# The first eight state channels of sequence 0 scanned inside the front of a hybrid RWKV, Mamba and FFN kernel

## The chip, the cores and the metric

One core of a Trainium2 chip runs the whole program in one launch. The metric is the device time of an execution in microseconds. The kernel before was timed three times; one more execution was taken with the hardware profiler, and all rows in this document are from that one.

## What is computed

The reference takes `x` of 4 sequences x 512 steps x 128 channels, in float32, through one layer: an RWKV time-mix (a running-maximum scan over time), an RWKV channel-mix, a gated FFN with int8-valued weights, a Mamba block with 256 inner channels, and the same gated FFN once more. The part that this change touches is Mamba's scan, with 16 states s for each inner channel d:

```python
dt = softplus(dbc[..., :DT_RANK] @ dt_proj_w + dt_proj_b)
Bm = dbc[..., DT_RANK:DT_RANK + D_STATE]
Cm = dbc[..., DT_RANK + D_STATE:]
A = -exp(A_log)
def step(h, inp):
    u_t, dt_t, b_t, c_t = inp
    h = exp(dt_t[..., None] * A) * h + (dt_t * u_t)[..., None] * b_t[:, None, :]
    y = einsum('bds,bs->bd', h, c_t)
    return (h, y)
...
y = ys + xc * D_skip
y = y * silu(z)
return y @ out_proj_w
```

`u` is `xc`, the input after a causal convolution with 4 taps and a SiLU.

## The kernel before, in words

Channels lie on the 128 partitions and time on the free axis. Each of the 4 sequences (`q`) has its own tiles: `X`, `U`, `H`, `XI`, `XC`, `SZ`, `DT`, `DU`, eight scratch tiles in `SCR`, and two PSUM banks `PS[q]` (halves `PA[q]`, `PB[q]`). The five engines have one instruction stream each, in a fixed order, with semaphores between them.

**The front** takes all four sequences through the first half of the layer, up to Mamba's inputs. On PE, ACT, DVE and POOL its order is a table of (step, sequence) pairs, written out by hand, one for each engine. For a sequence the last steps are: `normalise4` and `fourth_norm` (a layer norm; 6 DVE instructions `normalise`, line 885), `begin_conv` (ACT), `convolve` (line 1029: 6 SCALAR_TENSOR_TENSOR of 128x512 that read `XI` and `XC`, both in SBUF, line 1036), `conv_silu`, `x_projection` (rows of dt, B and C), `take_low`, `take_bc` and `take_stack` (ACT), `first_rest` and `second_rest` (DVE, lines 1043 and 1047: the B rows split in bfloat16 parts), the dt product, and `softplus` (ACT, line 756), which makes `DT[q]`. SP stores each sequence's B and C rows to DRAM (`bc_rows`).

**The loop** runs over 64 units n = 16 g + s, state s of sequence g. For each unit:

- ACT makes the decays, exp(dt A_s), as two instructions of 128x511 into one of two PSUM pairs `decay_ring` (`unit`, line 808).
- PE spreads row s of B over all partitions into PSUM (`spread`, line 500), and DVE multiplies it with `DU[g]` = dt u (`drive`, line 1093). For every fourth unit POOL makes that drive instead, in two halves, from a B row that SP has loaded over all partitions (`drive_apart`, line 1260).
- DVE scans along time (`scan`, line 1105, one TENSOR_TENSOR_SCAN of 128x1024: decays from PSUM, drives from SBUF).
- POOL multiplies the state with the C row that SP has loaded over all partitions (`weigh`, line 1245), and PE adds that term to the sequence's sum in PSUM (`total`, line 513, behind `begin_total`, line 507, which puts `xc` times `D_skip` there).

States are in a ring of 4 tiles, so a scan waits for the product of the unit 4 before. Between units stand the layer's other parts for the sequence before: `gate_y`, `add_mamba`, the second FFN, and `drive_input` on POOL (`DU` of the next sequence). The loop's first DVE instruction waits until all four `DT` are made (`dt_made`).

## Time and profile before

| what | us |
|---|---|
| runs of the kernel | 413.42, 414.15, 414.60 |
| their median | 414.15 |
| the profiled execution | 414.05 |
| its span, from the first to the last instruction | 412.30 |
| busy in the span: PE, DVE, ACT, POOL | 334.5, 336.3, 230.5, 255.6 |
| mean granted TensorE clock, share of full speed | 0.958 |

The span is cut into 40 slices of 10.3 us each. The front takes the first 16 of them, the loop ends in slice 37, and the tail of the last sequence takes the rest. In the view by slices a digit is the busy share of a slice in tenths; in the view by stretch the busy time of each engine stands with the number of its instructions behind it; in a timeline each row has start, duration, engine, line, operation, tiles written and read, and in brackets the idle time ahead of it with what ended it.

### The profile page before, as it was taken

To read this page: it belongs to the slowest core of one execution; us is meant where nothing else is said; L and a number is where in the kernel's file an instruction comes from. 1 tells how busy PE (TensorE), PEld (TensorE's weight loads), DVE (VectorE), ACT (ScalarE), POOL (GpSimd) and SP (SyncE) were. 2 spreads that over 40 slices of the span, in tenths; PEclk is the share of its full clock that TensorE was granted. 3 is DMA by queue.
4 is the path that set the end of the run, shared out by engine and by line. 5 is a ranking of instruction groups with operands and counts; after the bars stand their busy time and mean duration, and the time that the engine had idled before them with its cause. 6 is when DMAs were issued, how large, how long until landed. Compare 5 with 4: busy or idle time off the path is not lost.

```text
span 412.3 us, 3844 instructions
## 1 busy us (share of the span) xinstructions
PE 334.5 (81%) x1144; PEld 169.3 (41%) x1144; DVE 336.3 (82%) x503; ACT 230.5 (56%) x353; POOL 255.6 (62%) x186
## 2 busy tenths in 40 slices
PE   0899699999999998396667877788689987799865
PEld 0345467776646532032222332233325333254533
DVE  6799976675766594699999999989999999997412
ACT  2899479547571688645444445467445585254221
POOL 4454743522013100389999979999989999799010
PEclk9999899999999997579999989999999999999969
DMA  8200000000000000533323332233312533221000
GB/s 269 85 1 0 2 0 1 2 2 0 0 8 1 0 0 21 153 102 103 110 68 127 120 110 68 85 110 114 109 62 97 143 107 106 74 76 51 2 25 25
DMA packets 17559, 26.17 MB, mean 63 GB/s; under 512 B 1786, under 2 KB 6403, under 8 KB 17539
## 3 DMA queue, kind: packets, MB, share of 16 engines
q1 hardware_dynamic: 16194, 24.79, 19.2%
q10 hardware_dynamic: 1344, 1.14, 0.9%
q8 instruction: 9, 0.15, 0.2%
q14 instruction: 12, 0.09, 0.1%
HBM read 24.61 MB, written 1.31 MB: 63 GB/s over the span
## 4 chain that ended last, share of the span: by engine, by line
PE 35%; DVE 27%; issue 13%; ACT 11%; POOL 10%; DMA 2%; ACTq 0%; DVEq 0%; POOLq 0%
DVE SCR L1105 14%; DVE SCR L1093 7%; PE PS L299 7%; PE PS L292 7%; ACT PS L808 4%; POOL SCR L1245 4%; POOL XI L1245 2%; PE PS L388 2%; DMA ffn_int<-in_ffn_dram 2%; PE PS L513 2%; POOL SCR L1260 2%; PE PS L479 2%; PE PS L383 2%; PE PS L346 1%; PE PS L484 1%
## 5 line engine op out<-in xcount | busy, mean ns | idle before, releaser
L1105 DVE TENSOR_TENSOR_SCAN SCR<-PS,SCR 128x1024 f32<-128x1024 f32 x64 | 144.9, 2279 | 1.2 <-POOL SCR L1260 1.2
L808 ACT ACTIVATE PS<-DT,nega 128x511 f32<-128x511 f32 x128 | 83.0, 681 | 92.8 <-DVE SCR L1105 92.4
L1245 POOL TENSOR_TENSOR SCR<-SCR,PP 128x1024 f32<-128x1024 f32 x44 | 103.6, 2365 | 10.9 <-DVE SCR L1105 10.9
L513 PE MATMUL PS<-SCR,eye 128*128 128x512 f32 x176 | 85.6, 610 | 7.9 <-POOL SCR L1245 7.7
L1093 DVE TENSOR_TENSOR SCR<-DU,PS 128x1024 f32<-128x1024 f32 x48 | 57.5, 1198 | 1.3 <-PE PS L500 1.3
L1260 POOL TENSOR_TENSOR SCR<-DU,XI 128x512 f32<-128x512 f32 x32 | 40.9, 1280 | 26.4 <-DMA XI<-bc_rows 26.4
L513 PEld LDWEIGHTS PS<-SCR,eye 128*128 128x128 f32 x176 | 33.3, 195 | 41.2 <-issue 26.1
L1245 POOL TENSOR_TENSOR XI<-SCR,PP 128x1024 f32<-128x1024 f32 x20 | 47.4, 2377 | 2.5 <-DVE SCR L1105 2.5
L1164 POOL TENSOR_SCALAR rstd<-moments 128x4 f32<-128x4 f32 x20 | 4.5, 224 | 68.0 <-DVE moments L881 67.2
L500 PE MATMUL PS<-H,sel 128*128 128x512 bf16 x48 | 19.4, 405 | 32.7 <-DVE SCR L1093 31.2
L513 PE MATMUL PS<-XI,eye 128*128 128x512 f32 x80 | 37.8, 595 | 1.2 <-POOL XI L1245 1.2
L500 PEld LDWEIGHTS PS<-H,sel 128*128 128x128 bf16 x48 | 4.6, 97 | 62.5 <-DVE SCR L1093 59.4
L1170 POOL TENSOR_TENSOR rstd<-rstd,power 128x4 f32<-128x4 f32 (+1 forms) x20 | 25.8, 1290 | 1.7
L299 PEld LDWEIGHTS PS<-ffn,SCR 128*128 128x128 f32 x192 | 22.3, 192 | 4.9 <-DVE SCR L1056 3.1
L299 PE MATMUL PS<-ffn,SCR 128*128 128x128 f32 x192 | 23.1, 277 | 1.0 <-DVE SCR L1056 0.9
L286 PE MATMUL PS<-eye,SCR 128*128 128x128 f32 x64 | 10.4, 295 | 13.8 <-DVE SCR L893 13.8
L513 PEld LDWEIGHTS PS<-XI,eye 128*128 128x128 f32 x80 | 15.0, 191 | 14.8 <-issue 11.3
L1056 DVE TENSOR_TENSOR SCR<-PS,SCR 128x512 f32<-128x512 f32 x12 | 8.0, 677 | 15.1 <-PE PS L484 15.1
L1036 DVE SCALAR_TENSOR_TENSOR XC<-XI,vec,XC 128x512 f32<-128x512 f32 x24 | 16.8, 748 | 1.0 <-ACT XC L724 0.7
L877 DVE BATCH_NORM_STATS2 stats<-X 128x6 f32<-128x128 f32 x64 | 13.9, 280 | 3.3 <-DMA X<-in_x_dram 2.8
L286 PEld LDWEIGHTS PS<-eye,SCR 128*128 128x128 f32 x64 | 8.0, 151 | 20.3 <-issue 13.6
L893 DVE TENSOR_SCALAR SCR<-X,moments,rstd 128x128 f32<-128x128 f32 x48 | 14.1, 357 | 2.5 <-POOL rstd L1170 2.5
(148 smaller groups left out, 581.7 us busy)
## 6 DMA issues: line engine op xcount, KB each, us to landing
PP<-bc_rows SPq DMA_DIRECT2D x64, 256.0 KB, 3.1
XI<-bc_rows SPq DMA_DIRECT2D x16, 256.0 KB, 3.2
out_dram<-X SPq DMA_DIRECT2D x4, 256.0 KB, 3.0
ffn_int<-in_ffn_dram ACTq DMA_DIRECT2D x1, 576.0 KB, 8.1
X<-in_x_dram SPq DMA_DIRECT2D x2, 256.0 KB, 3.7
X<-in_x_dram ACTq DMA_DIRECT2D x2, 256.0 KB, 5.7
sel<-in_sel_dram SPq DMA_DIRECT2D x1, 512.0 KB
att<-in_att_dram SPq DMA_DIRECT2D x1, 256.0 KB, 6.3
```

The source lines that it names most:

```text
L286: last = nc.tensor.transpose(blocks(first_bank[k == 5][q])[:, n, :], blocks(src)[:, n, :], ident)
L292: last = mm(dst, w, src, start=(start and j == 0), stop=(j == len(terms) - 1), skip_group_check=True)
L299: last = mm(blocks(dst)[:, n, :], blocks(src)[:, n, :], w, start=(j == 0), stop=(j == len(srcs) - 1), skip_group_check=True)
L500: mm(bank_b, sel[:, s, :], ST[g], start=True, stop=True).then_inc(b_spread, 1)
L513: last = mm(bank_y[:, h, :], ident, term_ring[n % TERMS][:, h, :], start=False, stop=(n % NS == NS - 1), skip_group_check=True)
L808: last = activation(decay_ring[n % 2][:, h, 1:T], DT[g][:, h, 1:T], ACT.Exp, scale=nega[:, NS * h + s:NS * h + s + 1])
L1036: last = ve.scalar_tensor_tensor(out=XC[q][:, h, :], in0=XI[q][:, h, tap:tap + T], scalar=v(CONVW + TAPS * h + tap), in1=XC[q][:, h, :], o ...
L1093: ve.tensor_tensor(drive_ring[r], DU[n // NS][:], bank_b.unsqueeze(1).to_broadcast([P, DH, T]), ALU.mult).then_inc(driven, 1)
L1105: ve.tensor_tensor_scan(flat(state_ring[r]), flat(decay_ring[r % 2]), flat(drive_ring[r]), 0.0, ALU.mult, ALU.add).then_inc(scanned, 1)
L1170: gp.tensor_tensor(rstd[q][:, 0:m, :], rstd[q][:, 0:m, :], power[:, 0:m, :], ALU.pow).then_inc(rstd_made[k], 1)
L1245: gp.tensor_tensor(term_ring[n % TERMS], state_ring[r], c_ring[r].unsqueeze(1).to_broadcast([P, DH, T]), ALU.mult).then_inc(weighed, 1)
L1260: made = gp.tensor_tensor(drive_ring[APART][:, h, :], DU[g][:, h, :], b_ring[i % 2], ALU.mult)
```

## The change

Units 0 to 7 (states 0 to 7 of sequence 0) leave the loop, which now begins at unit 8. They are scanned in the front, behind sequence 0's softplus, with other resources: the decays go to `PS[0]`, one pair of banks and not a ring (`early_decay`, ACT); POOL makes all eight drives, whole, from B rows that SP loads (`early_drive_product`); the scan is on DVE (`early_scan`); POOL makes the products with C (`early_weigh`), the first three into `DU[1]` to `DU[3]`, and adds the other five to those three (`early_add`), so that PE adds three sums and not eight terms (`early_total`). The tables of the front on all four engines are rewritten, also ahead of sequence 0's softplus. SP loads the 8 B rows and 8 C rows before it stores the rows of sequences 1 to 3. Five semaphores of DVE become one that counts (`vector_part`).

```diff
+EARLY = 8
+ACCS = 3
...
+def drive_number(n):
+    return APART * ((n - EARLY) // RING) + n % RING
+def row_number(i):
+    return EARLY + i - EARLY // RING
+def summed(n):
+    return n - EARLY + 1 + ACCS
...
+        early_drive, early_state = [tiles(0, 0), tiles(0, 2)], [tiles(0, 4), tiles(0, 6)]
+        early_decay_pair, early_sum = PS[0], [DU[q][:] for q in range(1, 1 + ACCS)]
...
+                if k >= 2:
+                    sp.wait_ge(driven_apart, k - 1)
+                sp.dma_start(b_ring[k % 2], bc_rows[g][s:s + 1, :].to_broadcast([P, T])).then_inc(b_loaded[k % 2], 16)
+            def load_c(n):
                 g, s = divmod(n, NS)
                 if n >= RING:
                     sp.wait_ge(weighed, n - RING + 1)
                 sp.dma_start(c_ring[n % RING], bc_rows[g][NS + s:NS + s + 1, :].to_broadcast([P, T])).then_inc(c_loaded[n % RING], 16)
+            store_rows(0)
+            sp.wait_ge(conv_done, 1)
+            sp.wait_ge(bc_stored[0], 16)
+            sp.wait_ge(out_diff, B)
+            sp.wait_ge(kept_diff, B)
+            sp.wait_ge(added_diff, B)
+            for n in range(EARLY):
+                load_row(n, 0, n)
+                load_c(n)
+            for q in QS[1:]:
+                store_rows(q)
+            load_b(EARLY // RING)
+            for n in range(EARLY, NS * B):
+                load_c(n)
                 if n % RING == 0 and n + RING < NS * B:
                     load_b(n // RING + 1)
...
+            def early_total(k):
+                pe.wait_ge(weighed, EARLY)
+                pe.wait_ge(added_early, EARLY - ACCS)
+                for h in range(DH):
+                    last = mm(bank_y[:, h, :], ident, early_sum[k][:, h, :], start=False, stop=False, skip_group_check=True)
+                last.then_inc(y_summed, 1)
             def total(n):
...
+            spread(EARLY)
+            for n in range(EARLY, NS * B):
                 g, s = divmod(n, NS)
                 ahead = n + 2 if n % RING == APART - 1 else n + 1
                 if n % RING < APART and ahead < NS * B:
                     spread(ahead)
-                if s == LAG:
+                if n == EARLY:
+                    pe.wait_ge(scanned, EARLY)
+                if s == (LAG if g else EARLY):
                     begin_total(g)
-                if n >= LAG:
+                if n < EARLY + ACCS:
+                    early_total(n - EARLY)
+                if n >= EARLY + LAG:
                     total(n - LAG)
...
+            def early_decay(n):
+                act.wait_ge(scalars_set, 3)
+                act.wait_ge(dt_made, 1)
+                act.wait_ge(zeros_early, 1)
+                if n >= 1:
+                    act.wait_ge(scanned, n)
+                for h in range(DH):
+                    last = activation(early_decay_pair[:, h, 1:T], DT[0][:, h, 1:T], ACT.Exp,
+                                      scale=nega[:, NS * h + n:NS * h + n + 1])
+                last.then_inc(decayed, 1)
...
+                    (begin_conv, 0), (second_positive, 3), (silu2, 1), (second_squares, 3), (keep_gate, 0),
+                    (channel_tanh, 3), (third_norm, 2), (conv_silu, 0), (skip_weights, 3), (take_low, 0),
+                    (take_bc, 0), (silu0, 2), (take_stack, 0), (second_part, 0), (silu1, 2), (softplus, 0),
+                    (silu2, 2), (third_norm, 3), (early_decay, 0), (silu0, 3), (early_decay, 1), (silu1, 3),
+                    (silu2, 3), (early_decay, 2), (fourth_norm, 1), (early_decay, 3), (begin_conv, 1),
+                    (fourth_norm, 2), (early_decay, 4), (keep_gate, 1), (begin_conv, 2), (conv_silu, 1),
+                    (early_decay, 5), (take_stack, 1), (take_low, 1), (keep_gate, 2), (conv_silu, 2),
+                    (second_part, 1), (fourth_norm, 3), (take_bc, 1), (early_decay, 6), (begin_conv, 3), (take_bc, 2),
+                    (early_decay, 7), (take_stack, 2), (keep_gate, 3), (take_low, 2), (conv_silu, 3),
+                    (second_part, 2), (softplus, 1), (take_low, 3), (take_stack, 3), (take_bc, 3), (softplus, 2),
                     (second_part, 3), (softplus, 3)):
                 step(unit)
...
+            def part_made(last, key):
+                last.then_inc(vector_part, 1)
+                parts[key] = next(part_turn)
...
                 ve.tensor_tensor(DU[q][:], DT[q][:], XC[q][:], ALU.mult).then_inc(du_first, 1)
+                ve.memset(early_decay_pair[:, :, 0:1], 0.0).then_inc(zeros_early, 1)
+            def early_scan(n):
+                dve.wait_ge(driven_apart, n + 1)
+                dve.wait_ge(decayed, n + 1)
+                if 2 <= n < 2 + ACCS:
+                    dve.wait_ge(weighed, n - 1)
+                elif n >= 2 + ACCS:
+                    dve.wait_ge(added_early, n - 1 - ACCS)
+                ve.tensor_tensor_scan(flat(early_state[n % 2]), flat(early_decay_pair), flat(early_drive[n % 2]), 0.0,
+                                      ALU.mult, ALU.add).then_inc(scanned, 1)
...
+                    (third_stats, 2), (hidden1, 1), (normalise3, 2), (convolve, 0), (add_channels, 3),
+                    (third_stats, 3), (first_rest, 0), (hidden0, 2), (normalise3, 3), (second_rest, 0), (hidden1, 2),
+                    (first_drive_input, 0), (hidden2, 1), (hidden2, 2), (add_first_ffn, 1), (early_scan, 0),
+                    (fourth_stats, 1), (add_first_ffn, 2), (hidden0, 3), (fourth_stats, 2), (early_scan, 1),
+                    (hidden1, 3), (normalise4, 1), (hidden2, 3), (early_scan, 2), (normalise4, 2), (add_first_ffn, 3),
+                    (fourth_stats, 3), (early_scan, 3), (convolve, 1), (early_scan, 4), (convolve, 2),
+                    (first_rest, 1), (normalise4, 3), (early_scan, 5), (second_rest, 1), (early_scan, 6),
+                    (convolve, 3), (first_rest, 2), (early_scan, 7), (second_rest, 2), (first_rest, 3),
+                    (second_rest, 3)):
...
+            for n in range(EARLY, NS * B):
                 g, s = divmod(n, NS)
                 if g >= 1 and s == 0:
                     dve.wait_ge(du_made, g)
                 if n % RING != APART:
                     drive(n)
-                if n >= 1:
+                if n > EARLY:
                     scan(n - 1)
                 if g >= 1 and s == LAG - 1:
...
+            def early_drive_product(n):
+                pool.wait_ge(du_first, 1)
+                pool.wait_ge(b_loaded[n % 2], 16 * (n // 2 + 1))
+                if n >= 2:
+                    pool.wait_ge(scanned, n - 1)
+                gp.tensor_tensor(early_drive[n % 2], DU[0][:], b_ring[n % 2].unsqueeze(1).to_broadcast([P, DH, T]),
+                                 ALU.mult).then_inc(driven_apart, 1)
+            def early_weigh(n):
+                pool.wait_ge(scanned, n + 1)
+                pool.wait_ge(c_loaded[n % RING], 16 * (n // RING + 1))
+                dst = early_sum[n] if n < ACCS else early_state[n % 2]
+                gp.tensor_tensor(dst, early_state[n % 2], c_ring[n % RING].unsqueeze(1).to_broadcast([P, DH, T]),
+                                 ALU.mult).then_inc(weighed, 1)
+            def early_add(n):
+                pool.wait_ge(weighed, n + 1)
+                if n >= 2 * ACCS:
+                    pool.wait_ge(added_early, n - 2 * ACCS + 1)
+                gp.tensor_tensor(early_sum[n % ACCS], early_sum[n % ACCS], early_state[n % 2], ALU.add).then_inc(added_early, 1)
...
+                    (second_difference, 1), (kept_part, 3), (root3, 0), (add_streams, 2), (root2, 2), (set_ones, 2),
+                    (root3, 1), (second_difference, 2), (add_streams, 3), (root2, 3), (set_ones, 3), (root4, 0),
+                    (second_difference, 3), (root3, 2), (root3, 3), (early_drive_product, 0),
+                    (early_drive_product, 1), (early_weigh, 0), (root4, 1), (early_drive_product, 2), (root4, 2),
+                    (early_drive_product, 3), (early_weigh, 1), (early_drive_product, 4), (early_weigh, 2),
+                    (early_drive_product, 5), (early_weigh, 3), (root4, 3), (early_drive_product, 6), (early_add, 3),
+                    (early_weigh, 4), (early_add, 4), (early_weigh, 5), (early_drive_product, 7), (early_weigh, 6),
+                    (early_add, 5), (early_add, 6), (early_weigh, 7), (early_add, 7)):
                 step(unit)
...
+                    pool.wait_ge(y_summed, 1)
                 made = gp.tensor_tensor(DU[q][:, h, :], DT[q][:, h, :], XC[q][:, h, :], ALU.mult)
                 if h == DH - 1:
```

In the diff "..." stands for what is left out. What the tables do is seen in the order of the instructions on an engine. The lines of the changed kernel have other numbers: 1131 is the early scan, 1103 the convolution, 1113 and 1117 the two splits, 953, 954 and 958 `normalise`, 1176 and 1188 the loop's drive and scan; on POOL 1295, 1303 and 1310 are early drive, product and sum, and 1247 to 1253 the three instructions of a root; on PE 532, 539, 546 and 553 are spread, begin, early sum and total.

DVE at the end of the front, before, from the last normalising group to the loop's second drive:

```order
L888 TENSOR_SCALAR factor<-rstd 128x4
L889 SCALAR_TENSOR_TENSOR shift<-moments,rstd 128x4
L893 TENSOR_SCALAR SCR<-X,moments,rstd 128x128 x4
L1036 SCALAR_TENSOR_TENSOR XC<-XI,vec,XC 128x512 x18
L1043 TENSOR_TENSOR SCR<-PS,H 64x512
L1047 TENSOR_TENSOR H<-SCR,H 32x512
L1043 TENSOR_TENSOR SCR<-PS,H 64x512
L1047 TENSOR_TENSOR H<-SCR,H 32x512
L1043 TENSOR_TENSOR SCR<-PS,H 64x512
L1047 TENSOR_TENSOR H<-SCR,H 32x512
L1126 MEMSET PS 128x2 x2
L1093 TENSOR_TENSOR SCR<-DU,PS 128x1024 x2
```

And the same place in the changed kernel, from early scan 3 to the split of sequence 2:

```order
L1131 SCALAR_TENSOR_TENSOR SCR<-PS,SCR 128x1024
L1103 SCALAR_TENSOR_TENSOR XC<-XI,vec,XC 128x512 x6
L1131 SCALAR_TENSOR_TENSOR SCR<-PS,SCR 128x1024
L1103 SCALAR_TENSOR_TENSOR XC<-XI,vec,XC 128x512 x6
L1113 TENSOR_TENSOR SCR<-PS,H 64x512
L953 TENSOR_SCALAR factor<-rstd 128x4
L954 SCALAR_TENSOR_TENSOR shift<-moments,rstd 128x4
L958 TENSOR_SCALAR SCR<-X,moments,rstd 128x128 x4
L1131 SCALAR_TENSOR_TENSOR SCR<-PS,SCR 128x1024
L1117 TENSOR_TENSOR H<-SCR,H 32x512
L1131 SCALAR_TENSOR_TENSOR SCR<-PS,SCR 128x1024
L1103 SCALAR_TENSOR_TENSOR XC<-XI,vec,XC 128x512 x6
```

The 18 steps of three convolutions stood in one row; now early scans 3, 4 and 6 stand ahead of a convolution each, and scan 5 between them (the order list names a scan by its operands' form). Scan 7 stands behind the split's first part that follows.

POOL at the same place, before: the last two roots of the front and then the loop's first drive and products.

```order
L1164 TENSOR_SCALAR rstd<-moments 128x4
L1166 TENSOR_SCALAR rstd<-moments 128x4
L1170 TENSOR_TENSOR rstd<-rstd,power 128x8
L1164 TENSOR_SCALAR rstd<-moments 128x4
L1166 TENSOR_SCALAR rstd<-moments 128x4
L1170 TENSOR_TENSOR rstd<-rstd,power 128x8
L1260 TENSOR_TENSOR SCR<-DU,XI 128x512 x2
L1245 TENSOR_TENSOR SCR<-SCR,PP 128x1024 x4
```

Now, from the last root (of sequence 3) on, which stands behind six drives and four products:

```order
L1247 TENSOR_SCALAR rstd<-moments 128x4
L1249 TENSOR_SCALAR rstd<-moments 128x4
L1253 TENSOR_TENSOR rstd<-rstd,power 128x8
L1295 TENSOR_TENSOR SCR<-DU,XI 128x1024
L1310 TENSOR_TENSOR DU<-DU,SCR 128x1024
L1303 TENSOR_TENSOR SCR<-SCR,PP 128x1024
L1310 TENSOR_TENSOR DU<-DU,SCR 128x1024
L1303 TENSOR_TENSOR SCR<-SCR,PP 128x1024
L1295 TENSOR_TENSOR SCR<-DU,XI 128x1024
L1303 TENSOR_TENSOR SCR<-SCR,PP 128x1024
L1310 TENSOR_TENSOR DU<-DU,SCR 128x1024 x2
```

Between the front's roots and the loop there was nothing on POOL; 21 instructions of 128x1024 stand there now, in the order drive 0, drive 1, product 0, root 1, drive 2, root 2, drive 3, product 1, drive 4, product 2, drive 5, product 3, root 3, drive 6, sum 3, product 4, sum 4, product 5, drive 7, product 6, sums 5 and 6, product 7, sum 7.

PE at the start of the loop in the changed kernel (before, four spreads stood ahead of the begin):

```order
L532 MATMUL PS<-H,sel 128x512 x2
L539 MATMUL PS<-XC,fkw 128x512 x2
L546 MATMUL PS<-DU,eye 128x512 x2
L532 MATMUL PS<-H,sel 128x512
L546 MATMUL PS<-DU,eye 128x512 x2
L532 MATMUL PS<-H,sel 128x512
```

The begin of sequence 0's sum and the first early sum stand ahead of the third spread.

## Rows read from the trace of the kernel before

**Rows 1.** The page's 40 slices: DVE, POOL and the granted TensorE clock.
```profile
DVE  6799976675766594699999999989999999997412
POOL 4454743522013100389999979999989999799010
...
PEclk9999899999999997579999989999999999999969
```
**Rows 2.** Busy time by stretch: PE, PEld, DVE, ACT, POOL, then clock and DMA.
```profile
118.00:168.00 50.00, 45.10 (x155) 22.07 (x153) 30.55 (x75) 31.56 (x42) 6.20 (x10) 0.91 0.07 18
168.00:196.00 28.00, 17.86 (x36) 6.64 (x36) 26.59 (x18) 15.54 (x26) 22.02 (x12) 0.79 0.37 109
196.00:392.00 196.00, 156.37 (x465) 70.44 (x465) 186.70 (x148) 97.87 (x153) 178.06 (x103) 0.99 0.29 91
```
**Rows 3.** Timeline of DVE: the loop's start, and the scans of units 0 and 8.
```profile
168.13 0.07 DVE L1126 MEMSET PS<- 128x2 f32 x2 [1.76 <-ACT DT L756]
...
171.84 2.28 DVE L1105 TENSOR_TENSOR_SCAN SCR<-PS,SCR 128x1024 f32<-128x1024 f32 x1
...
196.08 2.28 DVE L1105 TENSOR_TENSOR_SCAN SCR<-PS,SCR 128x1024 f32<-128x1024 f32 x1
```
**Rows 4.** Timelines of ACT and DVE: first and last softplus, sequence 0's drive input.
```profile
117.69 1.02 ACT L756 ACTIVATE DT<-PS 128x1024 f32<-128x1024 f32 x1 [0.77 <-PE PS L419]
...
118.75 1.23 DVE L1051 TENSOR_TENSOR DU<-DT,XC 128x1024 f32<-128x1024 f32 x1 [0.94 <-ACT DT L756]
...
167.03 1.02 ACT L756 ACTIVATE DT<-PS 128x1024 f32<-128x1024 f32 x1 [1.38 <-PE PS L419]
```
**Rows 5.** The page's costliest groups: POOL's product, and the root's first instruction.
```profile
L1245 POOL TENSOR_TENSOR SCR<-SCR,PP 128x1024 f32<-128x1024 f32 x44 | 103.6, 2365 | 10.9 <-DVE SCR L1105 10.9
...
L1164 POOL TENSOR_SCALAR rstd<-moments 128x4 f32<-128x4 f32 x20 | 4.5, 224 | 68.0 <-DVE moments L881 67.2
```
**Rows 6.** Groups by line and form, 100 to 171 us: busy us, mean ns, idle before.
```profile
L1036 DVE SCALAR_TENSOR_TENSOR XC<-XI,vec,XC 128x512 f32<-128x512 f32 x24 | 16.8, 748 | 1.0 <-ACT XC L724 0.7
...
L893 DVE TENSOR_SCALAR SCR<-X,moments,rstd 128x128 f32<-128x128 f32 x20 | 5.6, 342 | 1.4 <-POOL rstd L1170 1.4
...
L808 ACT ACTIVATE PS<-DT,nega 128x511 f32<-128x511 f32 x3 | 1.9, 678 | 0.0
...
L808 ACT ACT_TABLE_LOAD x1 | 1.3, 1283 | 0.2 <-DVE PS L1126 0.2
```
**Rows 7.** DMA issues by line: size and time to landing.
```profile
XI<-bc_rows SPq DMA_DIRECT2D x16, 256.0 KB, 3.2
```
**Rows 8.** Timelines of POOL and DVE in the front, at three places.
```profile
24.67 1.27 POOL L1191 TENSOR_TENSOR SCR<-SCR 128x512 f32<-128x512 f32 x1 [2.21 <-ACT SCR L638]
24.83 1.66 DVE L951 TENSOR_TENSOR XI<-SCR,XI 128x512 f32<-128x512 f32 x1
...
43.93 1.10 POOL L1196 TENSOR_TENSOR SCR<-SCR,XI 128x512 f32<-128x512 f32 x1
43.98 1.13 DVE L893 TENSOR_SCALAR SCR<-U,moments,rstd 128x128 f32<-128x128 f32 x1
...
78.28 1.41 DVE L978 SCALAR_TENSOR_TENSOR SCR<-SCR,vec,H 128x512 f32<-128x512 f32 x2 [0.95 <-POOL SCR L1209]
...
78.33 0.76 POOL L1164 TENSOR_SCALAR rstd<-moments 128x4 f32<-128x4 f32 x1
```
**Rows 9.** One line's instructions (951): duration least, median and most in ns.
```profile
L951 DVE TENSOR_TENSOR XI<-SCR,XI x4: 665/686/1662, 24.8 to 57.6; 128x512 f32<-128x512 f32 x4
```
**Rows 10.** Timeline of PE at the loop's start: spread, begin and total of sequence 0.
```profile
170.06 0.61 PE L500 MATMUL PS<-H,sel 128*128 128x512 bf16 x1 [1.32 <-DVE SCR L1093]
...
175.69 3.62 PE L507 MATMUL PS<-XC,fkw 128*128 128x512 f32 x4
179.10 2.28 PE L513 MATMUL PS<-SCR,eye 128*128 128x512 f32 x4
```

More of the change, by code:

```diff
@@ L243, in _, with store_rows @@
             sp.dma_start(sel[:], sel_in[:, 0:NS, :]).then_inc(loaded_s, 16)
-            for q in QS:
+            def store_rows(q):
                 sp.wait_ge(bc_taken, q + 1)
@@ L469, in _ @@
[L469 to L471 removed]
+                    (turn1, 0), (turn1, 1), (turn1, 2), (key_product, 0), (turn1, 3), (key_product, 1), (added, 0),
+                    (value_product, 0), (key_product, 2), (added, 1), (receptance_product, 0), (value_product, 1),
@@ L519, in _ @@
             pe.wait_ge(skip_set, 1)
-            spread(0)
-            for n in range(NS * B):
+            spread(EARLY)
+            for n in range(EARLY, NS * B):
                 g, s = divmod(n, NS)
@@ L833, in _ @@
             act.wait_ge(zeros_set, 1)
-            for n in range(NS * B):
+            for n in range(EARLY, NS * B):
                 g, s = divmod(n, NS)
                 unit(n)
-                if RING <= s < 2 * RING:
-                    residual(g, s - RING)
+                first = EARLY if g == 0 else RING
+                if first <= s < first + NB:
+                    residual(g, s - first)
                 if g >= 1 and s in (NS - 5, NS - 4):
@@ L1127, in _ @@
             last.then_inc(zeros_set, 1)
-            for n in range(NS * B):
+            for n in range(EARLY, NS * B):
                 g, s = divmod(n, NS)
@@ L1265, in _ @@
             pool.wait_ge(stack3, B)
-            drive_apart(0, 0)
-            drive_apart(0, 1)
-            for n in range(NS * B):
+            drive_apart(EARLY // RING, 0)
+            drive_apart(EARLY // RING, 1)
+            for n in range(EARLY, NS * B):
                 g, s = divmod(n, NS)
@@ L1272, in _ @@
                     drive_apart(n // RING + 1, 0)
-                if n % RING == 0 and n >= 1:
+                if n % RING == 0 and n > EARLY:
                     drive_apart(n // RING, 1)
```

209 lines of the change are left out of this document (93 added, 116 removed).

## The prediction

> **What bounds the kernel now.** I read the page's 40 slices first, then busy time by stretch, then the timelines of the engines.
>
> The slices [rows 1] show two halves: in the front (slices 1 to 16) no engine is full; in the scan loop (from slice 17) DVE and POOL are both near 9. The stretches [rows 2] say it in numbers: from 196 to 392 us DVE is busy 186.7 of 196 us and POOL 178.1, so the loop is bound by DVE with POOL hardly below it. In the last 50 us of the front, 118 to 168 us, POOL is busy 6.2 us, DVE 30.6 and ACT 31.6. So the loop is where a unit costs a full DVE period, and the front is where POOL has room. The change moves eight units from the one to the other, and doubles what POOL does for each.
>
> **What leaves the loop.** DVE starts unit 0's scan at 171.84 and unit 8's at 196.08 [rows 3], 24.2 us for eight units, in a stretch where DVE is busy 26.6 of 28 us [rows 2]. That first scan comes 3.8 us after the end of the front's last softplus (168.05 [rows 4]), which the decay banks' memset at 168.13 waits for [rows 3]. After the change the same start-up brings unit 8. **-24.2 us.**
>
> **What the front takes on.** For the eight units POOL gets 8 drives, 8 products and 5 sums, each 128x1024 from two SBUF operands. The nearest row has 2.37 us [rows 5], so 21 x 2.37 less their overlaps = 49 us, where 6.2 us were busy. DVE gets 8 scans of 2.2 us (18 us). ACT gets 16 exponentials of 0.68 us (10.8 us) and, since they alternate with Silu, ten more table loads of 1.28 us (12.8 us) [rows 6]. With what they did before, POOL needs 55 us, ACT 55, DVE 48, in a stretch that had 50. So even by busy time alone the front cannot stay as long as it was.
>
> *When it can begin.* Nothing early starts before sequence 0 has its drive input, which DVE ends at 119.98 [rows 4]. The tables of all four engines are rewritten ahead of that point too. PE, nearly full until then, has the same steps ahead of sequence 0's last dt product as before, but for one product of the gated FFN in place of another, so I leave this at 120.0, 3 us either way. Rows of B and C land 3.2 us after issue [rows 7] and are asked for as soon as sequence 0's are stored, a few us earlier; SP's later ones wait on drives and products that are done 3 us or more before use. SP's queue I cost at nothing: its cover is POOL's own work, and without it a drive is up to 3.2 us later.
>
> *The walk without any contention.* I go down the three queues as the order lists give them, with durations of this trace. Scan 0 runs at 125.0 (behind the FFN sum of sequence 1), scan 1 at 131.0, scan 2 at 136.0 (ACT has to load the table twice for it), scan 3 at 141.4, then convolve 1 (4.25 us), scan 4 at 147.9, convolve 2, scan 5 at 157.4 and scan 6 at 162.3 (each waits for a POOL sum), convolve 3, scan 7 at 171.5. Behind it come two splits, sequence 3's dt product and its softplus: the front ends at 177, against 168. **+9 us.** POOL ends at about the same time, so the loop's POOL queue is no later than DVE's.
>
> *Contention.* This is the term that decides. The front of before shows POOL and DVE excluding each other [rows 8]. A product of POOL starts at 24.67; DVE's TENSOR_TENSOR from two SBUF tiles starts at 24.83 and takes 1.66 us, 0.67 when alone [rows 9]: it ends 0.55 us after POOL's instruction does. At 43.98 a normalising TENSOR_SCALAR, 0.34 us in the mean [rows 6], takes 1.13 us and ends just behind POOL's product of 43.93 to 45.03. At 78.33 POOL is the one to wait: 0.76 us for an operation of 0.22 [rows 5], ending between the two SCALAR_TENSOR_TENSORs of DVE from 78.28, the form that a convolve is made of. So they take turns, one instruction each. In the loop this never shows: DVE's scan and drive take one operand from PSUM there.
>
> The Trainium skill, "SBUF — State Buffer", section "Who interferes with whom", has a rule that speaks against this change: a DVE instruction with two SBUF inputs, or TENSOR_SCALAR in its two-port mode, and a GpSimd instruction that reads SBUF shut each other out for a whole instruction. The waits of [rows 8] agree. By that rule each convolve step, which reads XI and XC, waits as well, though no row here shows one beside POOL; with it the sum is the one below, and with waits for none but the two forms that [rows 8] show waiting on DVE it would be about 409.
>
> The DVE work that is now beside a busy POOL: three convolves of 6 steps (0.75 us each in the mean, with POOL idle beside them [rows 6]), and the normalising groups of sequences 1 and 2 (6 instructions, 1.2 us). The price of one turn lost lies between 0 and 2.37 us. I take 2.3, because DVE waited for the whole instruction of POOL in both rows that show it, and POOL's are now 2.37 us long. The number of turns is limited by what POOL has ready between two scans:
>
> - group of sequence 1, 133.8: only the end of drive 2 (0.4 us); POOL's power I take as no obstacle (if it is one: 2 to 4 us more).
> - scan 2 at 136.0; group of sequence 2, 138.2: the rest of drive 3, product 1, drive 4, product 2. It ends at 146.9, 7.5 us late.
> - scan 3 at 148.8; convolve 1, 151.0 to 159.8: drive 5, product 3. +4.5.
> - scan 4; convolve 2, 162.0 to 175.5: drive 6, sum 3, product 4, sum 4. +9.3.
> - scans 5 and 6, at 177.4 and 182.2; convolve 3, 184.8 to 196.1: product 6, sums 5 and 6. +7.
> - scan 7 at 196.8 to 199.0; then ACT and PE have sequence 3's rows, dt and softplus left, to 205.4.
>
> That is 28.3 us of lost turns; what the scans no longer wait for sums (5 us) the tail and one decay take back. The front ends at 205.4, 37.4 us later than before. **+28.4 us** on the +9.
>
> *The loop's start.* PE has to put sequence 0's begin and the first early sum ahead of drive 10's spread; before, four spreads came first. At that point a begin took 3.62 us and a total 2.28 [rows 10], as the granted clock is near 0.5 there [rows 1] after a stretch with little PE work, which the longer front has too. With the spread of unit 9 ready 2.6 us into the loop (its row at 170.06), drive 10 starts at 2.6 + 3.6 + 2.3 + 0.6 = 9.1 instead of 6: 3 us late. At the full clock it is 0.4. I take **+2.5**, nearer to the rows of this place.
>
> The rest costs nothing that I can see: residuals and drive inputs move by a few units inside the loop, where ACT and POOL have that room; the shared counter that replaces five semaphores adds no wait.
>
> **Sum.** The profiled execution took 414.05 us, 1.75 more than its span and 0.1 below the median of the runs. 414.05 - 24.2 + 9 + 28.4 + 2.5 = 429.75, so **430 us**. Its own bounds: with the sums and normalising groups losing half of their turns 418; with POOL's powers in the way too and PE at the low clock throughout 440.
>
> **Rivals.**
>
> 1. *No contention worth the name*: the waits of [rows 8] stay with short instructions, or POOL's longer products let DVE in. Then 414.05 - 24.2 + 9 + 2.5 = 401, faster; the least that ACT's 55 us allow is some 396. For it: the loop runs POOL and DVE both near full. Against it: there DVE has a PSUM operand each time. It decides at a front that grows by less than 24.2 - 2.5 = 21.7 us.
> 2. *DVE keeps its turn through a group*: a convolve's six steps start 0.7 us apart while each lasts 0.75, so POOL could be the one to wait. Then each group waits only for the one product that is running, and POOL's queue gets the 13 us of convolves and the normalising on top of its 55. The scans then wait for its sums: scan 5 at 167, scan 6 at 172, scan 7 at 186, the front ends near 193. 414.05 - 24.2 + 25 + 2.5 = 417. Against it: at 78.33 and at 43.93 POOL came in between two DVE instructions of one group.
> 3. *ACT is the bound*: 55 us of work from 118.7 end at 174, below all of the ends above; it only sets the floor of the first rival.
>
> **Chances.** Turn by turn, 430 (418 to 440): 0.68. Groups kept, 417 (411 to 422): 0.13, of which 0.05 within 0.3% of before and 0.02 below. No contention, 401 (396 to 408): 0.19. 0.3%, about 1.2 us, is what runs of this kernel can tell from no change. So faster 0.21, same 0.05, slower 0.74. The range leaves out the case without contention and the outer ends: 408 to 440.
>
> **What would show it.** In the profile after: the last softplus of the front near 205 us (177 would be rival 1, 193 rival 2); the convolve's SCALAR_TENSOR_TENSOR of sequences 1 to 3 at 1.5 us or more in the mean, with waits about as long as a POOL product, those of sequence 0 at 0.75; POOL's early products at 2.4 us, some 3.0; unit 8's scan to the end of the kernel as long as before but for the 2 or 3 us at drive 10. I am wrong if the convolve's steps stay at 0.75 us beside a busy POOL, or if sequence 0's drive input comes much before or after 120 us.

## The result and the profile after

The changed kernel takes **431.73 us** in the median of 4 runs (431.37 to 432.65), the kernel before 413.78 beside it (4 runs): ratio 1.0437, 95% interval 1.0408 to 1.0466. The execution profiled took 431.37 us, its span is 429.6 against 412.3, so 17.3 us more. A profile shows one execution, and those of one kernel lie up to 1.6% apart here (411.1 to 417.8 us in run 6), so a time read from a profile can be some us off its kernel's median.

The slices of the changed kernel, DVE, POOL and the granted clock, answer to [rows 1]: a slice is 10.7 us here, so the front now reaches into slice 20, and POOL is at work from slice 12 on.

```profile
DVE  6598786767669999977589999989999999999222
POOL 4446451513047958494479997999989999799210
...
PEclk9999699999999979595699999999989999899989
```

The stretch from 118 us, where that of [rows 2] begins, to the front's end, in the same columns: DVE is busy 76 of 89 us, ACT 57, POOL 62.

```profile
118.00:207.00 89.00, 55.19 (x164) 24.90 (x164) 75.96 (x93) 57.11 (x72) 61.69 (x32) 0.83 0.17 51
```

DVE's timeline answers to [rows 3] and [rows 4]: start, duration, line, tiles, and the idle time ahead in brackets.

```profile
123.87 1.23 DVE L1121 TENSOR_TENSOR DU<-DT,XC 128x1024 f32<-128x1024 f32 x1
...
138.07 0.82 DVE L953 TENSOR_SCALAR factor<-rstd 128x4 f32<-128x4 f32 x1
...
143.56 7.24 DVE L958 TENSOR_SCALAR SCR<-X,moments,rstd 128x128 f32<-128x128 f32 x4
...
154.81 8.35 DVE L1103 SCALAR_TENSOR_TENSOR XC<-XI,vec,XC 128x512 f32<-128x512 f32 x6
...
165.28 12.37 DVE L1103 SCALAR_TENSOR_TENSOR XC<-XI,vec,XC 128x512 f32<-128x512 f32 x6
...
188.01 9.85 DVE L1103 SCALAR_TENSOR_TENSOR XC<-XI,vec,XC 128x512 f32<-128x512 f32 x6 [0.74 <-ACT XC L779]
...
212.43 2.28 DVE L1188 TENSOR_TENSOR_SCAN SCR<-PS,SCR 128x1024 f32<-128x1024 f32 x1
216.40 1.22 DVE L1176 TENSOR_TENSOR SCR<-DU,PS 128x1024 f32<-128x1024 f32 x1 [1.68 <-PE PS L532]
```

The drive input ends at 125.10 (before: 119.98). PE reaches sequence 0's x projection 4.3 us later than it did; the two rows are from PE's timelines of the kernel before and the changed kernel:

```profile
110.90 1.02 PE L409 MATMUL PS<-XC,xpj 128*128 128x512 f32 x2
```

```profile
115.16 1.02 PE L446 MATMUL PS<-XC,xpj 128*128 128x512 f32 x2
```

The four normalising instructions of seq 2 take 7.24 us, and convolutions 1, 2 and 3, which took about 4.3 each, 8.35, 12.37 and 9.85. The front's last softplus, in ACT's timeline, ends at 208.64:

```profile
207.62 1.02 ACT L811 ACTIVATE DT<-PS 128x1024 f32<-128x1024 f32 x1
```

That is 40.6 us later than the 168.05 of [rows 4]. Unit 8's scan starts 3.79 us behind it, as unit 0's did, and from there to the end of the span it is 217.2 us, where it was 216.2 from the same scan at 196.08 [rows 3]. So 40.6 - 24.2 + 0.9 = 17.3: **the loop gave back what was forecast, and the front took 16 us more than that.**

How a turn is lost, from three short windows of the timelines of POOL and DVE in convolution 2:

```profile
165.53 2.67 POOL L1295 TENSOR_TENSOR SCR<-DU,XI 128x1024 f32<-128x1024 f32 x1 [1.54 <-DVE SCR L1131]
...
165.92 2.83 DVE L1103 SCALAR_TENSOR_TENSOR XC<-XI,vec,XC 128x512 f32<-128x512 f32 x1
...
168.17 2.78 POOL L1310 TENSOR_TENSOR DU<-DU,SCR 128x1024 f32<-128x1024 f32 x1
...
168.79 2.71 DVE L1103 SCALAR_TENSOR_TENSOR XC<-XI,vec,XC 128x512 f32<-128x512 f32 x1
```

The step of 165.92 ends 0.55 us behind the end of POOL's product of 165.53; the next step ends 0.55 us behind POOL's sum. POOL's own operations take 2.67 and 2.78 us here, and about 2.35 where no convolution runs. Over the kernel the 24 steps of the line read like this (least, median, most, in ns):

```profile
L1103 DVE SCALAR_TENSOR_TENSOR XC<-XI,vec,XC x24: 724/752/2840, 108.0 to 197.1; 128x512 f32<-128x512 f32 x24
```

Most steps are still at 0.75, and those that meet a POOL operation wait until it has ended. The median hides this; the most shows it.

### The profile page after: what moved, and what is told of

Read it like the earlier page. It is cut to its first block, busy times and chain, and to the rows that moved or that the text cites. A ratio compares the mean times of both kernels' runs of the same rounds, so it can differ in the third digit from the quotient of the medians.

```text
span 429.6 us, 3836 instructions
## 1 busy us (share of the span) xinstructions
PE 330.8 (77%) x1118; PEld 168.1 (39%) x1118; DVE 356.7 (83%) x498; ACT 241.3 (56%) x361; POOL 285.1 (66%) x195
## 4 chain that ended last, share of the span: by engine, by line
DVE 36%; PE 31%; issue 12%; ACT 12%; POOL 8%; DMA 1%; DVEq 0%; POOLq 0%; ACTq 0%
DVE SCR L1188 13%; DVE XC L1103 7%; PE PS L336 6%; DVE SCR L1176 6%; PE PS L329 4%; ACT PS L865 4%; DVE SCR L958 3%; POOL rstd L1253 2%; DVE SCR L1131 2%; POOL SCR L1356 2%; PE PS L383 2%; PE PS L323 2%; PE PS L553 2%; PE PS L384 2%; POOL XI L1356 2%
## 5 line engine op out<-in xcount | busy, mean ns | idle before, releaser
L865 ACT ACTIVATE PS<-DT,nega 128x511 f32<-128x511 f32 x112 | 72.7, 681 | 80.8 <-DVE SCR L1188 80.4
L553 PE MATMUL PS<-SCR,eye 128*128 128x512 f32 x152 | 73.7, 608 | 7.0 <-POOL SCR L1356 6.8
L1176 DVE TENSOR_TENSOR SCR<-DU,PS 128x1024 f32<-128x1024 f32 x42 | 50.4, 1200 | 3.0 <-PE PS L532 3.0
L1356 POOL TENSOR_TENSOR XI<-SCR,PP 128x1024 f32<-128x1024 f32 x18 | 42.6, 2377 | 2.5 <-DVE SCR L1188 2.5
L553 PEld LDWEIGHTS PS<-SCR,eye 128*128 128x128 f32 x152 | 28.4, 193 | 36.1 <-issue 22.6
L1368 POOL TENSOR_TENSOR SCR<-DU,XI 128x512 f32<-128x512 f32 x28 | 35.9, 1285 | 4.3 <-DMA XI<-bc_rows 4.3
L553 PE MATMUL PS<-XI,eye 128*128 128x512 f32 x72 | 34.7, 605 | 1.2 <-POOL XI L1356 1.2
L1103 DVE SCALAR_TENSOR_TENSOR XC<-XI,vec,XC 128x512 f32<-128x512 f32 x24 | 34.6, 1482 | 1.1 <-ACT XC L779 0.7
L323 PE MATMUL PS<-eye,SCR 128*128 128x128 f32 x64 | 12.8, 335 | 29.2 <-DVE SCR L958 29.2
L1295 POOL TENSOR_TENSOR SCR<-DU,XI 128x1024 f32<-128x1024 f32 x8 | 19.5, 2437 | 11.8 <-DVE SCR L1131 6.1
L532 PEld LDWEIGHTS PS<-H,sel 128*128 128x128 bf16 x42 | 4.1, 99 | 48.1 <-DVE SCR L1176 44.5
L958 DVE TENSOR_SCALAR SCR<-X,moments,rstd 128x128 f32<-128x128 f32 x48 | 21.1, 502 | 0.9 <-POOL rstd L1253 0.8
```

Source lines behind the costliest of these rows:

```text
L323: last = nc.tensor.transpose(blocks(first_bank[k == 5][q])[:, n, :], blocks(src)[:, n, :], ident)
L553: last = mm(bank_y[:, h, :], ident, term_ring[n % TERMS][:, h, :], start=False, stop=(n % NS == NS - 1), skip_group_check=True)
L865: last = activation(decay_ring[n % 2][:, h, 1:T], DT[g][:, h, 1:T], ACT.Exp, scale=nega[:, NS * h + s:NS * h + s + 1])
L958: last = ve.tensor_scalar(blocks(tile(q, 0))[:, n, :], blocks(src[q])[:, n, :], moments[q][:, n, 0:1], rstd[q][:, m, n:n + 1], ALU.subtrac ...
L1103: last = ve.scalar_tensor_tensor(out=XC[q][:, h, :], in0=XI[q][:, h, tap:tap + T], scalar=v(CONVW + TAPS * h + tap), in1=XC[q][:, h, :], o ...
L1176: ve.tensor_tensor(drive_ring[r], DU[n // NS][:], bank_b.unsqueeze(1).to_broadcast([P, DH, T]), ALU.mult).then_inc(driven, 1)
```

## The experiments

Twelve kernels were run, in four groups, each beside the kernel before (medians 413.4 to 414.3). The edits are shown shortened.

**1. What the reads cost: write-only operations.** Each of POOL's 21 early operations becomes four fills that only write (the early drives, products and sums are not computed):

```
-  gp.tensor_tensor(early_drive[n % 2], DU[0][:], b_ring[n % 2]..., ALU.mult)
+  for _ in range(2):
+      for h in range(DH):
+          gp.memset(early_drive[n % 2][:, h, :], 0.0)
```

> The changed kernel, but each of POOL's 21 early operations (8 drives, 8 products, 5 sums) is replaced by four memsets of 128x512 that write the same tile and read nothing, about as long together (2.1 us); the early drives, products and sums are left out of the computation, all waits stay. Theory (POOL's reads and DVE's two-operand instructions take turns): the convolution's steps fall from 1.48 to 0.75 us in the mean, the front ends near 182 us instead of 208.6, the kernel takes 405 us (402 to 410). Rival (the front is longer because of the queues: 55 us of POOL work, ten table loads, hand-overs between engines): steps and front stay within 4 us of the changed kernel, 427 to 432 us.

Measured: **411.8 us** (10 runs), 0.996 of before (0.993 to 0.9989). DVE's timeline (two of the three convolutions, and the memset that follows the front), with ACT's last softplus:

```profile
147.31 4.29 DVE L1104 SCALAR_TENSOR_TENSOR XC<-XI,vec,XC 128x512 f32<-128x512 f32 x6
...
171.66 4.31 DVE L1104 SCALAR_TENSOR_TENSOR XC<-XI,vec,XC 128x512 f32<-128x512 f32 x6 [1.39 <-ACT XC L780]
...
187.81 1.02 ACT L812 ACTIVATE DT<-PS 128x1024 f32<-128x1024 f32 x1 [1.08 <-PE PS L457]
...
188.91 0.07 DVE L1210 MEMSET PS<- 128x2 f32 x2 [1.46 <-ACT DT L812]
```

The convolutions are back at 4.3 and the front ends at 188.83: the turns are worth 19.8 us of front, 19.9 of time. (Four fills take 2.0 us, an operation 2.35, so some of this may be POOL's shorter work.) But the time is 7 us above the expected 405: without these turns the front is still 20.8 us longer than before, where I had 9.

**2 and 3. The same in the kernel before.** Eight spare 128x1024 products on POOL, which nothing needs, meant to run beside convolutions 1 to 3; and in their place 32 fills of about the same time in all:

```
+  gp.tensor_tensor(DU[1 + k % 3], ffn[...], ffn[...], ALU.mult)      # products, k = 0 to 7
+  gp.memset(DU[1 + k % 3][:, h, :], 0.0)                             # fills, four for each k
```

> The kernel before, with nothing of the change, but 8 spare multiplications of 128x1024 from SBUF to SBUF on POOL behind the front's last root, where POOL was idle and DVE does convolutions 1 to 3; nobody waits for their results. Theory: each is one turn lost for a convolution's step, 8 x 2.3 = 18 us; steps 0.75 to 1.5 us in the mean over all 24, kernel 430 to 434 us (above 425 in any case). Rival (POOL's work beside DVE's costs nothing by itself): 414 us, steps at 0.75 us.

> As the run with spare reads, but the spare POOL work is 32 memsets of 128x512 (about 16 us together), which write SBUF and read nothing. Theory (it is the read side that is shared): 414 us, within 2 us of the kernel before, steps at 0.75 us. Rival (any POOL access to SBUF, writes too, or POOL's semaphores, hold DVE up): 425 us or more.

Measured: **429.51** with the products (ratio 1.0364, 1.0313 to 1.0416), **415.08** with the fills (1.0027, 1.0004 to 1.005). DVE and POOL with the products:

```profile
142.80 7.47 DVE L894 TENSOR_SCALAR SCR<-X,moments,rstd 128x128 f32<-128x128 f32 x4
150.19 17.55 DVE L1037 SCALAR_TENSOR_TENSOR XC<-XI,vec,XC 128x512 f32<-128x512 f32 x18
...
140.89 15.74 POOL L1217 TENSOR_TENSOR DU<-ffn 128x1024 f32<-128x1024 f32 x8
```

And DVE's 18 steps with the fills:

```profile
143.21 12.75 DVE L1037 SCALAR_TENSOR_TENSOR XC<-XI,vec,XC 128x512 f32<-128x512 f32 x18
```

POOL's eight products start with the last normalising group and end at 156.6. Until then DVE gets through that group (four large instructions 7.47 instead of 1.11, a small one 1.85 instead of 0.17) and some three of convolution 1's steps; all 18 steps take 17.55 instead of 12.76. So 15.7 us of POOL's work that nobody waits for cost the kernel 15.6 us. DVE itself loses 12.8 of them, more at the normalising instructions than at the convolutions, where I had looked for it; the rest comes behind the convolutions.

**4. The order alone.** The kernel before with the four tables of the changed kernel, without the early steps:

```
-  (normalise4, 3), (convolve, 1), (convolve, 2), (convolve, 3), (first_rest, 1), ...
+  (convolve, 1), (convolve, 2), (first_rest, 1), (normalise4, 3), (second_rest, 1), (convolve, 3), ...
```

> The kernel before with the front's four order tables of the changed kernel, from which the early steps are taken out; all 64 units are in the loop. Sequence 0's drive input came 5 us late in the changed kernel (125.1 instead of 120.0 us). Theory: that is the order's doing and stays in the path: drive input near 125, kernel 419 us (416 to 421). Rival (the lateness comes from the early work, or later steps make up for it): 412 to 415 us.

Measured: **427.07** (1.0328, 1.0264 to 1.0391), above both ranges; the front ends at 183.91 in the profiled execution, which took 430.22. DVE waits in it for things that the new order puts late:

```profile
153.24 4.31 DVE L1036 SCALAR_TENSOR_TENSOR XC<-XI,vec,XC 128x512 f32<-128x512 f32 x6 [3.54 <-ACT XC L724]
...
167.65 4.31 DVE L1036 SCALAR_TENSOR_TENSOR XC<-XI,vec,XC 128x512 f32<-128x512 f32 x6 [6.36 <-ACT XC L724]
```

So a new theory: the order costs 13 us and the turns 20. The next pair tests it.

**5 and 6. The old order with the early steps put in**, once with POOL's real operations, once with fills (then the early states are not computed):

```
+  (add_first_ffn, 1), (early_scan, 0), ... (normalise4, 2), (early_scan, 1), ... (normalise4, 3), (early_scan, 2),
+  (convolve, 1), (early_scan, 3), (convolve, 2), (early_scan, 4), (convolve, 3), (early_scan, 5), ...
```

> The changed kernel's early work, all of it, with the kernel before's four orders, into which only the 37 early steps are put (the fourth norms of all sequences ahead of convolutions 1 to 3, GpSimd's square roots of seqs 1 and 2 straight behind the first two early drives). Theory (the new order by itself costs some 13 us, the turns between VectorE and GpSimd some 20): sequence 0's drive input comes back to 120 from 125.1, the front's last softplus ends near 195 to 200 instead of 208.6, time 418 to 424. Rival (the orders do not matter once the early scans are there): 429 to 433. Second rival (in this order the scans meet VectorE's instructions in worse places, and ScalarE's early decays stand ahead of other work): over 433.

> The same as the kernel with the old order, but GpSimd's 21 early operations are four 128x512 memsets each, which only write: the early states of sequence 0 are left out of the result. Theory (order and turns add up to what the front grew by): front's last softplus near 178 to 182, time 401 to 406, and convolution steps at 0.75. Rival (the 18.2 us of scans and ScalarE's ten table loads are what is left without the turns, whatever the order): 410 to 413, as with the new order and memsets (411.8).

Measured: **430.48** (1.0424, 1.0374 to 1.0474) and **415.13** (1.0015, 0.9974 to 1.0056). The theory falls, and so does 6's rival by its range (410 to 413): the times are 1.3 us below and 3.3 us above what the new order gives with the same POOL work (431.7 and 411.8), although seq 0's drive input is earlier here (121.8 and 118.7). I read the 13 us of the order alone as the gaps that it leaves for the scans, which are not paid again with scans in them: ahead of the three convolutions DVE waits 12.0 us in kernel 4 and 2.7 in kernel 1. The turns cost 15 us in this order, and what the front grows by without turns, some 20 us, is not the order's doing alone, as both orders have it.

**7. One operand from PSUM.** Convolutions 1 to 3 of the changed kernel read PSUM instead of the copy in SBUF:

```
-  scalar_tensor_tensor(out=XC[q][:, h, :], in0=XI[q][:, h, tap:tap + T], ...)
+  late = TAPS - 1 - tap
+  scalar_tensor_tensor(out=XC[q][:, h, late:T], in0=PS[q][:, h, 0:T - late], ...)
```

> The changed kernel, where convolutions 1 to 3 read their shifted input from PSUM instead of from its copy in SBUF, so that a step has one operand in SBUF and not two (the copy by ScalarE falls away, and the gate products of these sequences wait for the convolution's end). GpSimd's early work is as in the changed kernel. Theory (a step waits for a GpSimd operation only when both its operands are read from SBUF): the 18 steps go back from 30.6 us to about 13.5, the normalising group of seq 2 stays at 7.2, and the time falls by 12 to 17 us, to 414 to 420. Rival (a step waits beside GpSimd whatever it reads): 18 steps at 25 us or more, 428 to 433.

Measured: **425.01** (1.0304, 1.0256 to 1.0352). The line's instructions, and DVE beside POOL:

```profile
L1105 DVE SCALAR_TENSOR_TENSOR XC<-PS,vec,XC x18: 723/741/750, 152.9 to 183.9; 128x509 f32<-128x509 f32 x6, 128x510 f32<-128x510 f32 x6, 128x511 f32<-128x511 f32 x6
```

```profile
141.70 7.24 DVE L958 TENSOR_SCALAR SCR<-X,moments,rstd 128x128 f32<-128x128 f32 x4
...
159.32 4.26 DVE L1105 SCALAR_TENSOR_TENSOR XC<-PS,vec,XC 128x509 f32<-128x509 f32 x6
169.66 0.69 DVE L1115 TENSOR_TENSOR SCR<-PS,H 64x512 f32<-64x512 f32 x1 [6.09 <-ACT H L804]
...
160.08 2.35 POOL L1297 TENSOR_TENSOR SCR<-DU,XI 128x1024 f32<-128x1024 f32 x1
162.39 2.35 POOL L1312 TENSOR_TENSOR DU<-DU,SCR 128x1024 f32<-128x1024 f32 x1
```

Here all 18 steps stay below 0.75 us beside POOL's products, and POOL's products stay at 2.35, while the normalising group of seq 2, edited in nothing, takes 7.24 as before. For the convolution's steps that settles the mechanism: it is the second operand in SBUF. The normalising TENSOR_SCALAR, with one tensor operand in SBUF, waits all the same. Of the 17 us that the steps no longer wait, the time gets 6.7, less than the 12 to 17 of the theory: PE's gate products now wait for the convolution's end (2.44, 2.95 and 4.80 us), and DVE waits for ACT instead.

**8. Both together**, and **10. gates first, normalising on ACT**: the old order with PSUM operands; then the new order with PSUM operands, the gate products moved ahead of the input products, and ACT doing the fourth normalisations of seqs 1 to 3.

```
+  pe.wait_ge(conv_done, q + 1)      # 8: gates(q), the bank is free only now
...
+  (turn4, 1), (gates, 1), (inputs, 1), (turn4, 2), (gates, 2), (inputs, 2), ...      # 10, TensorE
+  activation(normalised block n, X[q] block n, Identity, bias=shift, scale=rstd)     # 10, ScalarE
```

> Both together: the old order with the early steps put in, and convolutions 1 to 3 reading PSUM. Theory (order and turns are separate costs, and only the normalising instructions still take turns): 404 to 411, faster than both kernels. Rival (the gate products behind the convolutions, or the turns of the normalising groups, take the place of what is saved): 412 to 420.

> The changed kernel with all its early work, and three edits against the turns: convolutions 1 to 3 read PSUM (one SBUF operand), with these sequences' gate products and their silu moved ahead of the input products so that nothing waits for the convolution; the fourth normalisation of seqs 1 to 3 goes to ScalarE (four 128x128 activations each), its factor to GpSimd; the steps of the four tables behind the third sequence's hidden part follow suit. Theory (the turns cost 20 us, and without them the front is what VectorE, ScalarE and the scans need): convolution steps at 0.75, no normalising group over 2 us, front's last softplus at 180 to 188, time 402 to 411, so faster than both kernels. Rival (ScalarE with its table loads, or TensorE at its lower clock, takes the place of the turns): front at 192 or later, 415 to 425.

Measured: **433.11** (1.0478, 1.0441 to 1.0516) and **427.25** (1.0303, 1.0256 to 1.0349). Both theories fall, and both times are above the rivals' ranges too. Why kernel 8 is the slowest of all was not separated; its front ends at 209.3. In kernel 10 no convolution is over 4.3 us and DVE has none of the normalising TENSOR_SCALARs of seqs 1 to 3, yet the front ends at 207.7 (in the slowest of its executions, 430.95), as TensorE and ACT hand work to each other in the middle of it. PE, ACT and one stretch (the columns of [rows 2]):

```profile
149.27 2.05 PE L438 MATMUL PS<-SCR,inp 128*128 128x512 f32 x2 [3.54 <-ACT SZ L797]
...
153.91 0.78 ACT L784 ACTIVATE SCR<-PS,vec 128x512 f32<-128x512 f32 x1 [4.79 <-PE PS L324]
```

```profile
150.00:160.00 10.00, 7.93 (x13) 3.04 (x12) 4.04 (x7) 3.56 (x6) 7.43 (x7) 0.56 0.27 86
```

Two matmuls take 2.05 us there at a granted clock of 0.56, near the lower of the two levels, and 1.02 at the full one; DVE is busy 4 of 10 us. I had priced the hand-over at the full clock.

**9, 11 and 12. The scans and the table loads.** The old order with fills again, with scans of 32 elements (9) or with decays as a scaled copy, which needs no table (11); and the changed kernel itself with that copy (12).

```
-  ve.tensor_tensor_scan(state, decay, drive, ...)
+  ve.tensor_tensor_scan(state[:, 0:32], decay[:, 0:32], drive[:, 0:32], ...)        # 9
-  activation(early_decay_pair[:, h, 1:T], DT[0][:, h, 1:T], ACT.Exp, scale=nega[...])
+  activation(early_decay_pair[:, h, 1:T], DT[0][:, h, 1:T], ACT.Copy, scale=0.1)    # 11, 12
```

> The old order with write-only early operations of GpSimd (as in the run before, whose front ended its last softplus at 188.7 with seq 0's drive input at 118.7), and each of the eight early scans cut from 128x1024 to its first 32 elements: the early states are left out of the result. ScalarE's 16 early decays with their table loads, the stores and loads, and all waits stay. Theory (what the front grows by without turns is the scans' own time on VectorE, 8 x 2.28 = 18.2 us, moved and not hidden, since VectorE is what the front waits for): the front ends 14 to 17 us earlier, near 172 to 175, time 395 to 401. Rival (ScalarE's decays and table loads, and what waits behind them, set the longer front): it ends at 183 or later, time 408 or more.

> The old order with write-only early operations of GpSimd once more (415.1, front at 188.7, 70 behind seq 0's drive input), and the 16 early decays of ScalarE computed as a scaled copy in place of the exponential, so that none of them loads a table or makes another function load one: the early decays' values and the early states are left out. The scans have their full length. Theory (without turns it is ScalarE's queue, with its 15 more table loads of 1.28 us, that sets the front): the front's last softplus ends 8 to 16 us earlier, at 172 to 181, time 399 to 407. Rival (the steps wait for each other across engines in this order, and the loads are hidden in those waits): 186 or later, 411 or more.

> The changed kernel as it is, turns and all, with the 16 early decays as a scaled copy in place of the exponential: ten table loads fewer (12.8 us of ScalarE), and the early decays' values are left out. Theory (VectorE's turns cover most of ScalarE's loads, as ScalarE waits 13.3 us for convolutions there): 425 to 430, a gain of 2 to 7 us. Rival (turns and loads add up, each on the path): 415 to 421.

Measured: **410.01** (0.9893, 0.9855 to 0.9931), **409.41** (0.9872, 0.9824 to 0.9921) and **432.01** (1.041, 1.0363 to 1.0458). Seq 0's drive input varies between runs and orders, so I count the front from its end to the end of the last softplus: 48.1 us before, 70.0 with fills alone (kernel 6), **67.4 with short scans, 67.4 without table loads**. Taking 16.6 us of scans off DVE (8 times 0.21 instead of 2.28), or 19 us of loads off ACT (15 times 1.28), gives 2.6 us each. DVE with short scans waits for ACT, here and once more for 5.02:

```profile
174.55 0.69 DVE L1117 TENSOR_TENSOR H<-SCR,H 32x512 bf16<-32x512 f32 x1 [7.24 <-ACT H L809]
```

Without loads it is DVE that goes without a gap through three scans and three convolutions, from 149.18 to 168.4. (Of kernel 11's 5.7 us against kernel 6, the profiles explain 2.4 by their spans, 409.8 and 407.4, 2.2 of it in the front; kernel 6's profile is of one of its fastest executions.) The rival of 9 holds; 11 has its rival's front (186.6) and a time between the two ranges. In the chain of work that ended last, followed back from the front's end to the drive input, ACT holds 37 of the 67.4 us with short scans, and DVE 32 of them without loads, where kernel 6 has DVE with 20 and ACT with 13 of 70.0. So when one of the two is made short, the chain goes by the other. POOL's queue has a share that no run took away: in kernels 6 and 11 it holds 12 us of the chain, as a normalising group of DVE waits for a root that stands behind fills (kernel 11):

```profile
148.00 0.17 DVE L952 TENSOR_SCALAR factor<-rstd 128x4 f32<-128x4 f32 x1 [4.47 <-POOL rstd L1251]
```

What scans and loads taken away together give was not tried. In the changed kernel the loads cost nothing that can be told (432.0 against 431.7), so neither the theory of 12 nor its rival holds. There ACT waits for DVE's convolutions, and without loads it waits longer: its longest such wait grows from 6.31 to 9.21 us.

## Why the prediction came out, and where it did not

The total, 430 against 431.7, came out, and the turns that decide it are there. Its sum did not come out step by step: **two terms of the front were off in opposite directions, by about 12 and 9 us.** That the total is within 2 us is luck: with one of the two errors alone it would have been some 421 or 442.

- *The loop, -24.2.* As forecast: eight periods are gone, and the stretch behind unit 8's scan is as long as it was but for 1 us.
- *Sequence 0's drive input at 120.0.* Missed: 125.10. I had looked at the products just ahead of it and set the rest of the tables at nothing; PE comes to seq 0's x projection at 115.16, 4.3 us later than before. It was named as one of the things that would make me wrong. But the time hardly hangs on it: with the old order it comes at 121.8, and the kernel takes 430.5.
- *The walk without contention, +9.* The step that failed most: it measures 20.8 (188.83, the write-only kernel), 3.9 of it up to the late drive input and 16.9 behind it. I walked down three queues, DVE, ACT and POOL, and let each wait be covered by another queue's work.
- *What the walk left out.* PE is not among the three, and "no engine is full" in the front was a misreading: PE is busy 45.1 of the 50 us of [rows 2], and 20.0 of the 20 us from 100 to 120. In the chain that ended last, PE holds 35 of the 48 us behind the drive input before, and 33 of 65 in the write-only kernel (ACT 15, DVE 6); with the turns it is DVE, 51 of 84. PE's clock has a part in it: from 134 to 184 us the write-only kernel is granted 0.70 to 0.85 in the mean of every 10 us, and ten pairs of matmuls of its front take 1.7 to 2.1 us, where before the clock stays at the full level to 159.5 and four pairs are that slow. Six more at some 0.9 us each, not all of them on the chain, make an estimate of 4 to 5 us of the 16.9.
- *Why gaps did not take the scans.* For the old order, I read runs 9 and 11 so: scans on DVE and decays with loads on ACT fill two queues alongside each other, and the old steps, which pass between both, wait for the longer one each time. The gaps that DVE had in this stretch were waits of a chain on other engines (DVE holds 3 of the 48 us before); they moved along with it and were not filled. What each engine's share is in the changed order no run separates.
- *The turns, +28.4.* The mechanism was right and is now shown with real operations: two-operand steps wait (run 2 in the kernel before), one-operand steps do not (run 7), POOL's writes alone do not hold them up (runs 1 and 3, 12.75 us for the 18 steps). The size was too large: 19.8 in the front. By place I had 7.5, 4.5, 9.3 and 7 us for the normalising group and the three convolutions; the rows show 6.1, 4.1, 8.1 and 5.6, so 24, of which some 4 do not reach the front's end.
- The Trainium skill, "SBUF — State Buffer", section "Who interferes with whom", has this lock for a DVE instruction with two SBUF inputs against a GpSimd instruction that reads SBUF. By that rule the convolution steps wait, which no row of before showed: the trace agrees, with 2.83 us for a step of 0.75, with 0.74 for the PSUM form, and with 415.1 us for the fills.
- *The loop's start, +2.5.* Right in kind, drive 10 waits for PE, but 1.7 us; the loop as a whole lost 0.9. The granted clock is near its lower level there before, as read, but not after "little PE work": it is 1.00 from 150 to 159.5 and 0.50 from there to 168, and PE is busy 8.0 of the 9.5 us ahead of the fall.
- *Rival 1*, no contention, 401: not the case, and its price was wrong with the walk: 411.8 is what the new order takes without turns. *Rival 2*, DVE keeping its turn through a group: excluded by the rows of 165.92 and 168.79, one POOL operation between two steps. *Rival 3*, ACT as the bound: in the changed kernel it isn't (run 12). Without turns, in the old order, it holds most of the chain when the scans are short (run 9), which I had ruled out by its busy time.

No version with all of the work beat the kernel before: even with POOL's early work reduced to fills it is within half a per cent of it. Whether an order exists that lets the scans into DVE's gaps stays open.

## What to carry to other kernels

Work moved into the gaps of a stage is free only if the gaps are not waits of the stage's own chain: here 18 us of scans on DVE and 24 us or more on ACT, with POOL only filling, cost 17 to 22 us behind the drive input, though DVE was busy 31 of 50 us and ACT 32; the chain hung on PE, busy 45. Before work is given to an idle GpSimd, count the instructions of VectorE beside it that read two operands from SBUF, and its TENSOR_SCALARs; here each convolution step that met one of GpSimd's lost up to 2.1 us, nearly that one's whole length, and with one operand in PSUM none did. A repair that frees one engine by a longer hand-over between others has to be priced with their waits, at the clock that they will have.

## What the runs showed of the hardware

- TENSOR_SCALAR, with one tensor operand in SBUF, takes turns as well: 7.24 us for four of 128x128 that take 1.11 alone, and 0.82 us for one of 128x4 at 138.07, which takes 0.16 in the kernel before. Beside fills it is longer too, though less so: 1.53 us for such four in run 3, where the two-operand steps stay at their length.
- POOL waits as well: its 128x1024 operations take 2.67 to 2.79 us beside two-operand convolution steps and 2.35 beside the PSUM form.
- Spare reads on an engine that was idle cost the kernel about as long as they last, in this one place: 15.6 us for 15.7 us of POOL's time (run 2).
